# Causal attention: the minima of two heads subtracted on GpSimd, one exponential for both on ScalarE, and the token addition next to VectorE's output copy

## The chip, the cores and the metric

The kernel runs on one core of one Trainium2 chip. The metric is the device time of one execution in microseconds. Three runs of the kernel before took 1391.19, 1392.87 and 1395.86 us; the median is 1392.87 us. All stages of the kernel run one after the other in one launch, with a barrier of all engines between stages; the change touches the first stage alone.

## The reference, cut to what matters

The input is x, 16 batches of 256 tokens of width 128. The program computes four layers, each added to its input: a causal attention with a bias by distance (stage a), a mixture of experts, a rotary attention, and the mixture of experts once more. Stage a is:

```python
h = layernorm(x)
q, k, v = (h @ W).reshape(b, n, 16, 8).transpose(0, 2, 1, 3)   # for Wq, Wk, Wv: 16 heads of 8
sim = einsum('bhid,bhjd->bhij', q, k) * 8 ** -0.5 + bias[bucket(j - i)]
sim = where(j > i, -big, sim)
out = einsum('bhij,bhjd->bhid', softmax(sim), v)
x = x + out @ Wo + bo
```

Because of the mask only 384 of the 512 columns of a head's scores are computed: queries 0 to 127 see 128 keys, queries 128 to 255 see 256.

## The kernel before, in words

Stage a is `causal_attention`, L89 to L564. A batch has 16 heads in GROUPS = 4 groups of GH = 4 heads. One batch and group is here called a unit, and there are 64. A unit is written g0, g1, g2 or g3 by its group. The heads of a unit are numbered 0 to 3. Head i has its own PSUM bank S[i] for the scores and its own bank K[i] for its transposed probabilities.

Each engine runs a list written out by hand (`stepper`, L135: batch 0, a loop over two batches at a time, the last batch, and one trailing step for work that lags). Engines meet through semaphores. In unit u the lists are:

- TensorE (L332 to L375): the scores of unit u (`scores`, L275), which need every score bank of unit u-1 read by VectorE (`mx`). Then probabilities times values of unit u-2 (`attend_v`, L286), which need all four copies of its transposed probabilities (`pta` from ScalarE, `ptv` from VectorE). Then preparation: in g0 the transposed tokens of the next batch, in g1 its projections to queries and keys, in g2 the turned-back output and the values, in g3 the output projection (`project_out`, L317). Then the transposes of unit u-1 in the order head 1, (the turned output `turn_o` of unit u-2, L304), head 3, head 2, head 0. Head 2 in g3 waits for `x_done`, because the output projection lies in its bank K[2].
- VectorE (L538 to L563): for each head two instructions of `add_bias` (L483). They take the scores from PSUM, change their sign, add the bias, write `prob` in SBUF and take the minimum along the row into `shift`. After heads 0 and 1 it copies the output of unit u-2 (`copy_o`, L492; it lets `turn_o` go). Then, in g0, the low part of the transposed tokens (`low_x`, L470). Then head 2, `normalise` of unit u-2 (L498, needs `turn_o`), in g3 the addition of the projected output to the tokens (L557, in bank K[2]), head 3, and the copies of the transposed probabilities of heads 1 and 0 of unit u-1 (`copy_p`, L511).
- ScalarE (L428 to L449): for each head two exponentials (`exps`, L408; L411 for 128 columns, L412 for 256), each with its row's minimum as bias and scale -1, in place in `prob`. The order is head 0, a preparation copy, heads 1 and 2, the copies of heads 3 and 2 of unit u-1 (L419), head 3.
- GpSimd (L182 to L243): once a batch `lanes_of_q` (L219, a product of 1024 columns) and `prep_n` (L203, three operations of 256 columns). It has no part in a unit.

`prob` has two sets of buffers, for even and odd units; so has `prob_t`.

Of the kernel before, what the change touches and what calls it, by code (L numbers as in the profile page):

```python
# [15 lines left out]
NB = 16  # L16
# [72 lines left out]
def causal_attention(nc, ctx, x, ident, x_in, wq, wk, wv, wo, bo, rel_emb, buckets, lanes):  # L89
# [7 lines left out]
    def sb(name, shape, dt=F32):  # L97
# [17 lines left out]
    prob = [sb(f"prob{n}", [128, CAUSAL]) for n in range(2 * GH)]  # L115
# [12 lines left out]

    names = ("w_loaded rel_loaded hot_loaded lane_loaded x0_loaded x_loaded bo_loaded w_split dist_done dist_copied dist_stored "
             "bias0 bias1 bias2 bias3 v_cleared prep mv veps gated rstd xc xn xt xth xtl xb qk qks qm v vs "  # L130
             "sc mx ex tr1 tr3 trh tr pta ptv ot ots on norm o of ofs wo x_done msk")
    s = ctx.enter_context(semaphores(nc, "a_", names))
    LOOPS = (NB - 2) // 2

# [47 lines left out]
    @blk.gpsimd  # L182
    def _(pool):
        nc.gpsimd.memset(rel[32:64, :], -BIG).then_inc(s["msk"], 1)
        pool.wait_ge(s["msk"], 1)
        nc.gpsimd.memset(consts[:, 0:1], EPS)
        nc.gpsimd.memset(consts[:, 1:2], -0.5).then_inc(s["v_cleared"], 1)
        for u in range(2):
            nc.gpsimd.memset(v_pad[u][:, :, :, 0:DH], 0.0)
            nc.gpsimd.memset(v_pad[u][:, :, :, DH + 1:LANE], 0.0)  # L190
            last = nc.gpsimd.memset(v_pad[u][:, :, :, DH:DH + 1], 1.0)
        last.then_inc(s["v_cleared"], 1)
        pool.wait_ge(s["v_cleared"], 2)

        def deviations(tiles, batches, count):

            two = lambda c: consts[:, c:c + 1].broadcast_to([128, tiles.stop - tiles.start])
            pool.wait_ge(s["mv"], batches)
            nc.gpsimd.tensor_tensor(rstd[:, 0, tiles], mv[:, tiles, 1], two(0), ALU.add).then_inc(s["veps"], 1)
            pool.wait_ge(s["veps"], count)  # L200
            nc.gpsimd.tensor_tensor(rstd[:, 1, tiles], rstd[:, 0, tiles], two(1), ALU.pow).then_inc(s["rstd"], 1)

        def prep_n(b):  # L203
            tiles = bass.ds(2 * b, NH)
            per_token = lambda of: of.rearrange("p (t a) -> p t a", a=1).broadcast_to([128, NH, D])
# [12 lines left out]

        def lanes_of_q(b, par):  # L219
            pool.wait_ge(s["qks"], b + 1)  # L220
            if not (isinstance(b, int) and b < 2):
                pool.wait_ge(s["sc"], GROUPS * (b - 1))
            nc.gpsimd.tensor_tensor(q_lane[par][:, :, :],  # L223
                                    qk[par][:, 0:N].rearrange("p (a n) -> p a n", a=1).broadcast_to([128, GROUPS, N]),
                                    lane[:, :].rearrange("p (g a) -> p g a", a=1).broadcast_to([128, GROUPS, N]),
                                    ALU.mult).then_inc(s["qm"], 1)

        deviations(slice(0, NH), 1, 1)
        prep_n(0)
# [5 lines left out]
        lanes_of_q(1, 1)  # L235
        prep_n(2)
        with pool.Fori(0, (NB - 4) // 2) as i:
            for u in range(2):
                lanes_of_q(2 * i + 2 + u, u)
                prep_n(2 * i + 3 + u)  # L240
        lanes_of_q(NB - 2, 0)
        prep_n(NB - 1)
        lanes_of_q(NB - 1, 1)  # L243

    @blk.tensor
    def _(pe):
# [38 lines left out]

        def attend_v(b, par, g):  # L286
            unit = GROUPS * b + g
            pe.wait_ge(s["pta"], 2 * unit + 2)
            pe.wait_ge(s["ptv"], 2 * unit + 2)
            if g == 0:  # L290
                pe.wait_ge(s["vs"], b + 1)
            for kt, cols, src in ((0, slice(0, 256), slice(0, 256)), (1, slice(128, 256), slice(256, CAUSAL))):
# [4 lines left out]

        def transpose_p(b, g, i):
            for c in range(3):
                last = nc.tensor.transpose(K[i][:, 128 * c:128 * c + 128], prob[GH * (g % 2) + i][:, 128 * c:128 * c + 128],  # L300
                                           ident[:, :])
            return last

# [28 lines left out]
        def iteration(b, par, attend, prep):  # L332
            for g in range(GROUPS):
# [5 lines left out]
                if m is not None:  # L339
                    attend_v(*m)  # L340
                elif n is not None and not first(b):
                    pe.wait_ge(s["pta"], 2 * unit - 2)
                if g == 0 and prep:
                    transpose_x(b + 1)
                if g == 1 and prep:
# [5 lines left out]
                if g == 3 and last_batch is not None:  # L351
                    project_out(b - 1)
                if n is not None:
                    need(pe, s["ptv"], 2 * unit - 2)
                    pe.wait_ge(s["ex"], GH * (unit - 1) + 2)
                    transpose_p(n[0], n[2], 1).then_inc(s["tr1"], 1)
                if m is not None:
                    turn_o(m[0], m[2])
                if n is not None:
                    pe.wait_ge(s["ex"], GH * unit)  # L360
                    transpose_p(n[0], n[2], 3).then_inc(s["tr3"], 1)
                    if g == 0 and prep:
                        pe.wait_ge(s["xtl"], b + 2)
# [15 lines left out]
    def _(act):  # L379
# [26 lines left out]
            nc.scalar.copy(of_t[:, :], K[2][:, 0:N]).then_inc(s["ofs"], 1)  # L406

        def exps(b, g, i):  # L408
            at = GH * (g % 2) + i
            act.wait_ge(s["mx"], GH * (GROUPS * b + g) + i + 1)  # L410
            nc.scalar.activation(prob[at][:, 0:128], prob[at][:, 0:128], ACT.Exp, bias=shift[:, at, 0:1], scale=-1.0)  # L411
            nc.scalar.activation(prob[at][:, 128:CAUSAL], prob[at][:, 128:CAUSAL], ACT.Exp, bias=shift[:, at, 1:2],  # L412
                                 scale=-1.0).then_inc(s["ex"], 1)

        def copy_p(b, g, i, done):
            unit = GROUPS * b + g
            act.wait_ge(s[done], unit + 1)
            need(act, s["ot"], unit - 1)
            nc.scalar.copy(prob_t[g % 2][1][:, i % 2, :], K[i][:, 0:CAUSAL]).then_inc(s["pta"], 1)  # L419

        high_x(0)
        copy_qk(0, 0)
# [4 lines left out]

        def iteration(b, par, attend, prep):  # L428
            for g in range(GROUPS):
                if attend:  # L430
                    exps(b, g, 0)
                if g == 0 and prep:
                    high_x(b + 1)
                if g == 1 and prep:
# [4 lines left out]
                    copy_back(b - 1)  # L439
                if g == 2 and prep:  # L440
                    copy_v(b + 1, 1 - par, K[2])
                if attend:
                    exps(b, g, 1)
                    exps(b, g, 2)
                if (n := behind(b, par, g, 1)) is not None:
                    copy_p(n[0], n[2], 3, "tr3")
                    copy_p(n[0], n[2], 2, "trh")
                if attend:
                    exps(b, g, 3)  # L449
        stepper(iteration, act)  # L450

    @blk.vector
    def _(dve):
# [28 lines left out]

        def add_bias(b, g, i):  # L483
            at = GH * (g % 2) + i
            nc.vector.tensor_tensor_reduce(out=prob[at][:, 0:128], in0=S[i][:, 0:128], in1=bias[:, g, i, 128:256],
                                           scale=-SCALE, scalar=BIG, op0=ALU.add, op1=ALU.min,
                                           accum_out=shift[:, at, 0:1])
            nc.vector.tensor_tensor_reduce(out=prob[at][:, 128:CAUSAL], in0=S[i][:, 128:CAUSAL], in1=bias[:, g, i, :],  # L488
                                           scale=-SCALE, scalar=BIG, op0=ALU.add, op1=ALU.min,
                                           accum_out=shift[:, at, 1:2]).then_inc(s["mx"], 1)  # L490

# [46 lines left out]
        def iteration(b, par, attend, prep):  # L538
            for g in range(GROUPS):
# [4 lines left out]
                    add_bias(b, g, 1)  # L544
                if m is not None:
                    copy_o(m[0], m[2])
                if g == 0 and prep:
                    low_x(b + 1)
                if attend:
                    add_bias(b, g, 2)  # L550
                if m is not None:
                    normalise(*m)
                if g == 3 and not first(b):
                    dve.wait_ge(s["wo"], b)
                    dve.wait_ge(s["xb"], b)
                    tiles = bass.ds(2 * (b - 1), 2)
                    nc.vector.tensor_tensor(x[:, tiles, :], x[:, tiles, :], K[2][:, 0:N].rearrange("p (t d) -> p t d", t=NH),  # L557
                                            ALU.add).then_inc(s["x_done"], 1)
                if attend:
                    add_bias(b, g, 3)  # L560
                if n is not None:
                    copy_p(n[0], n[2], 1, "tr1")
                    copy_p(n[0], n[2], 0, "tr")  # L563
        stepper(iteration, dve)  # L564

# [1094 lines left out]
```

## Time and profile before

| quantity | value |
|---|---|
| median of three runs | 1392.87 us |
| the profiled execution | 1390.2 us |
| its span in the trace | 1388.4 us |
| TensorE matmul busy | 1231.9 us, 89% of the span |
| VectorE busy | 989.8 us, 71% |
| ScalarE busy | 773.5 us, 56% |
| GpSimd busy | 632.6 us, 46% |
| stage a | from the start to about 339 us |

Shares of the span are means over stages that have different limits. Stage a has to be read by itself. In the rows below PE is TensorE's matmuls, PEld its weight loads (both are given for the same instruction, and the start of the load is where the instruction leaves the queue), DVE is VectorE, ACT is ScalarE and POOL is GpSimd. An instruction's duration is longer than the distance to the next one on its engine, because neighbours overlap; the distance is what it costs a full engine.

### The profile page before, as it was taken

Reading aid. Unit: us, or ns where it says so; the run is one execution under the profiler, and the core shown is the slowest. Engines: PE = TensorE matmul, PEld = TensorE weight load, DVE = VectorE, ACT = ScalarE, POOL = GpSimd, SP = SyncE. Lnnn points to the kernel's source line nnn. Section 1 sums busy time; section 2 is a strip of 40 time slices with the busy share of each in tenths; the row PEclk is TensorE's granted clock in tenths of the full one; section 3 lists DMA queues with packets and bytes.
Section 4 is the critical chain, followed back from the end, with each engine's and each line's share of the span. In section 5 each row is a group of like instructions: output and inputs, shape, how many; then the busy total and the mean of one; then the engine's idle time right before and its main releaser. Section 6 shows DMA issues by size and latency. Waiting matters only on the chain. (4 is left out here: it accounts for less than half of the span.)

```text
span 1388.4 us, 38564 instructions
## 1 busy us (share of the span) xinstructions
PE 1231.9 (89%) x13002; PEld 994.3 (72%) x13002; DVE 989.8 (71%) x3163; ACT 773.5 (56%) x2274; POOL 632.6 (46%) x713
## 2 busy tenths in 40 slices
PE   2999888996958998699999999999999997949996
PEld 1666666664954888578887888787887876936886
DVE  4888888887767448587777777777777764766456
ACT  1888888885325330566666666666666662316320
POOL 4222211211315220587777777777777763305210
PEclk9999999998978999899999999999999998969998
DMA  5000000000001210200000000000000000001302
GB/s 135 6 1 0 0 0 0 0 0 17 1 0 39 88 57 4 78 2 2 1 0 1 0 1 0 1 0 1 0 0 0 0 1 17 0 24 42 91 28 63
DMA packets 31650, 24.50 MB, mean 18 GB/s; under 512 B 3803, under 2 KB 29948, under 8 KB 31548
## 3 DMA queue, kind: packets, MB, share of 16 engines
q1 hardware_dynamic: 29020, 20.16, 5.0%
q10 hardware_dynamic: 2528, 3.15, 0.9%
q8 instruction: 44, 0.72, 0.2%
q14 instruction: 58, 0.48, 0.1%
HBM read 21.00 MB, written 2.29 MB: 17 GB/s over the span
## 5 line engine op out<-in xcount | busy, mean ns | idle before, releaser
L1424 ACT ACTIVATE b_prob<-b_S,b_shift 128x256 f32<-128x256 f32 x512 | 236.9, 481 | 197.7 <-DVE b_shift L1490 197.7
L1227 POOL TENSOR_TENSOR b_prob<-b_prob,b_r_sum 128x512 f32<-128x512 f32 x256 | 260.7, 1039 | 129.1 <-DVE b_r_sum L1497 128.7
L1490 DVE TENSOR_REDUCE b_shift<-b_S 128x2 f32<-128x512 f32 x256 | 158.9, 682 | 63.0 <-PE b_S L1304 62.9
L1313 PE MATMUL b_K<-identity,b_prob 128*128 128x128 f32 x1024 | 134.1, 277 | 8.2 <-DVE b_o_t L1509 3.4
L300 PE MATMUL a_K<-identity,a_prob 128*128 128x128 f32 x768 | 118.2, 279 | 14.8 <-DVE tokens L557 9.4
L223 POOL TENSOR_TENSOR a_q_lane<-a_qk,a_lane 128x1024 f32<-128x1024 f32 x16 | 30.3, 1893 | 217.1 <-ACT a_qk L393 217.1
L1313 PEld LDWEIGHTS b_K<-identity,b_prob 128*128 128x128 f32 x1024 | 111.6, 141 | 23.0 <-issue 14.5
L412 ACT ACTIVATE a_prob<-a_prob,a_shift 128x256 f32<-128x256 f32 x256 | 127.8, 499 | 0.0
L1328 PE MATMUL b_K<-b_prob_t,b_v 128*64 128x256 f32 x1024 | 124.6, 385 | 1.8 <-DVE b_prob_t L1502 1.8
L411 ACT ACTIVATE a_prob<-a_prob,a_shift 128x128 f32<-128x128 f32 x256 | 103.3, 403 | 38.7 <-DVE a_shift L488 27.2
L1424 ACT ACTIVATION_READ_ACCUMULATOR b_prob<-b_S,b_shift 128x1 f32 x512 | 108.5, 212 | 0.0
L488 DVE CUSTOM_DVE_ANT_0 a_prob<-a_S,a_bias 128x256 f32<-128x256 f32 x256 | 107.3, 419 | 0.0
L300 PEld LDWEIGHTS a_K<-identity,a_prob 128*128 128x128 f32 x768 | 85.4, 141 | 30.1 <-DVE tokens L557 13.0
L1328 PEld LDWEIGHTS b_K<-b_prob_t,b_v 128*64 128x64 f32 x1024 | 68.3, 136 | 50.1 <-issue 20.6
L1502 DVE COPY b_prob_t<-b_K 128x512 f32<-128x512 f32 x128 | 88.1, 688 | 16.9 <-PE b_K L1313 9.0
L1038 DVE TENSOR_TENSOR f_e_hid<-f_e_act_g,f_e_U 128x512 f32<-128x512 f32 x64 | 44.0, 688 | 70.6 <-ACT f_e_act_g L1015 70.6
L1304 PE MATMUL b_S<-b_rot 32*128 32x256 f32 x1024 | 85.7, 404 | 4.1 <-ACT b_prob L1424 3.4
L1015 ACT ACTIVATE f_e_act_g<-f_e_G 128x512 f32<-128x512 f32 x64 | 38.3, 598 | 86.2 <-PE f_e_U L1068 86.2
L1221 POOL TENSOR_TENSOR b_rot<-b_scaled,b_turned 128x512 f32<-128x512 f32 x64 | 81.7, 1276 | 8.4 <-POOL b_turned L1218 6.0
L887 POOL TENSOR_TENSOR f_w_w_lo<-f_w_w_in,f_w_w_hi 128x512 fp32r<-128x512 f32 x32 | 41.0, 1285 | 93.3 <-ACT f_w_w_hi L883 93.3
L1218 POOL TENSOR_TENSOR b_turned<-b_swapped,b_turn_s 128x512 f32<-128x512 f32 x64 | 82.5, 1289 | 0.8 <-DVE b_swapped L1484 0.6
L1278 PE MATMUL b_K<-b_xt_hi,b_w_hi 128*128 128x256 f32 x252 | 78.4, 311 | 2.5 <-DVE b_xt_lo L1477 2.5
(220 smaller groups left out, 3227.6 us busy)
## 6 DMA issues: line engine op xcount, KB each, us to landing
f_w_w_in<-wg SPq DMA_DIRECT2D x32, 128.0 KB, 2.2
f_w_w_in<-wu SPq DMA_DIRECT2D x32, 128.0 KB, 2.1
f_w_w_down<-wd SPq DMA_DIRECT2D x32, 128.0 KB, 2.1
out<-tokens SPq DMA_DIRECT2D x1, 2048.0 KB, 8.7
a_bias<-a_bias_by_distance SPq DMA_DIRECT2D x32, 32.0 KB
a_bias<-a_bias_by_distance ACTq DMA_DIRECT2D x32, 32.0 KB
b_w_in<-b_wqk SPq DMA_DIRECT2D x1, 768.0 KB, 5.1
b_w_in<-b_wv SPq DMA_DIRECT2D x1, 512.0 KB
```

What stands on the lines that cost most here:

```text
L300: last = nc.tensor.transpose(K[i][:, 128 * c:128 * c + 128], prob[GH * (g % 2) + i][:, 128 * c:128 * c + 128], ident[:, :])
L411: nc.scalar.activation(prob[at][:, 0:128], prob[at][:, 0:128], ACT.Exp, bias=shift[:, at, 0:1], scale=-1.0)
L412: nc.scalar.activation(prob[at][:, 128:CAUSAL], prob[at][:, 128:CAUSAL], ACT.Exp, bias=shift[:, at, 1:2], scale=-1.0).then_inc(s["ex"], 1)
L488: nc.vector.tensor_tensor_reduce(out=prob[at][:, 128:CAUSAL], in0=S[i][:, 128:CAUSAL], in1=bias[:, g, i, :], scale=-SCALE, scalar=BIG, op0 ...
L1218: nc.gpsimd.tensor_tensor(turned[:, :], swapped[g % 2][:, :], turn_s[:, :], ALU.mult).then_inc(s["tu"], 1)
L1227: nc.gpsimd.tensor_tensor(prob[at][:, :, :], prob[at][:, :, :], r, ALU.mult).then_inc(s["scaled"], 1)
L1304: last = nc.tensor.matmul(S[i][:, N * t:N * t + N], of[rows, g, 128 * t:128 * t + 128], of[rows, g, N:W], start=(part == 0), stop=(part == 1))
L1313: last = nc.tensor.transpose(K[i][:, N * kt + 128 * t:N * kt + 128 * t + 128], prob[at][:, t, 128 * kt:128 * kt + 128], ident[:, :])
L1328: last = nc.tensor.matmul(K[0][DH * e:DH * e + DH, N * p:N * p + N], v[par][:, kt, DH * h:DH * h + DH], prob_t[GH * (g % 2) + i][:, kt, :] ...
L1424: last = nc.scalar.activation(prob[at][:, t, :], S[i][:, N * t:N * t + N], ACT.Exp, bias=shift[:, at, t:t + 1], accum_out=total[:, at, t:t ...
L1490: nc.vector.tensor_reduce(shift[:, at, :], S[i][:, :].rearrange("p (t k) -> p t k", t=NH), AX.X, ALU.max, negate=True).then_inc(s["mx"], 1)
L1502: nc.vector.tensor_copy(prob_t[GH * (g % 2) + i][:, :, :], K[i][:, :].rearrange("p (k q) -> p k q", k=NH)).then_inc(s["ptv"], 1)
```

## The change: what it does

`prob` becomes two tiles of four heads, one for each parity, so that heads 0 and 1 of a unit lie side by side. A new GpSimd function, `below`, waits for the minima of heads 0 and 1 and subtracts them in place, with one operation for the 128 columns of both heads and one for the 256 columns. ScalarE then takes both heads (768 columns) in one exponential with scale -1 and no bias from `shift`; heads 2 and 3 are as before. ScalarE also takes the copy of head 1 from VectorE, now first in its list, and the new exponential stands behind the copies of unit u-1. GpSimd's list is now written by unit: `below` in each, `lanes_of_q` for the next batch in g2, `prep_n` for the batch after that in g3. VectorE's token addition in g3 moves from behind `normalise` to right behind `copy_o`.

```diff
+        def below(b, g):
+            unit = GROUPS * b + g
+            pool.wait_ge(s["mx"], GH * unit + 2)
+            for cols, t in ((slice(0, 128), 0), (slice(128, CAUSAL), 1)):
+                two = prob[g % 2][:, 0:2, cols]
+                last = nc.gpsimd.tensor_tensor(two, two, shift[:, GH * (g % 2):GH * (g % 2) + 2, t:t + 1].broadcast_to(
+                    [128, 2, cols.stop - cols.start]), ALU.subtract)
+            last.then_inc(s["less"], 1)
...
+        def iteration(b, par):
+            for g in range(GROUPS):
+                below(b, g)
+                if g == 2 and not (isinstance(b, int) and b + 1 >= NB):
+                    lanes_of_q(b + 1, 1 - par)
+                if g == 3 and not (isinstance(b, int) and b + 2 >= NB):
+                    prep_n(b + 2)
...
         def attend_v(b, par, g):
-            pe.wait_ge(s["pta"], 2 * unit + 2)
-            pe.wait_ge(s["ptv"], 2 * unit + 2)
+            pe.wait_ge(s["pta"], 3 * unit + 3)
+            pe.wait_ge(s["ptv"], unit + 1)
...
                 if n is not None:
-                    need(pe, s["ptv"], 2 * unit - 2)
-                    pe.wait_ge(s["ex"], GH * (unit - 1) + 2)
+                    need(pe, s["pta"], 3 * unit - 3)
+                    need(pe, s["ptv"], unit - 1)
+                    pe.wait_ge(s["ex01"], unit)
                     transpose_p(n[0], n[2], 1).then_inc(s["tr1"], 1)
...
-                    pe.wait_ge(s["ex"], GH * unit)
+                    pe.wait_ge(s["ex"], 2 * unit)
                     transpose_p(n[0], n[2], 3).then_inc(s["tr3"], 1)
...
+        def exps_of_two(b, g):
+            act.wait_ge(s["less"], GROUPS * b + g + 1)
+            two = prob[g % 2][:, 0:2, :]
+            nc.scalar.activation(two, two, ACT.Exp, scale=-1.0).then_inc(s["ex01"], 1)
...
         def iteration(b, par, attend, prep):
             for g in range(GROUPS):
-                if attend:
-                    exps(b, g, 0)
                 if g == 0 and prep:
                     high_x(b + 1)
...
+                n = behind(b, par, g, 1)
+                if n is not None:
+                    copy_p(n[0], n[2], 1, "tr1")
                 if attend:
-                    exps(b, g, 1)
                     exps(b, g, 2)
-                if (n := behind(b, par, g, 1)) is not None:
+                if n is not None:
                     copy_p(n[0], n[2], 3, "tr3")
                     copy_p(n[0], n[2], 2, "trh")
                 if attend:
+                    exps_of_two(b, g)
                     exps(b, g, 3)
...
                 if m is not None:
                     copy_o(m[0], m[2])
+                if g == 3 and not first(b):
+                    dve.wait_ge(s["wo"], b)
+                    dve.wait_ge(s["xb"], b)
+                    tiles = bass.ds(2 * (b - 1), 2)
+                    nc.vector.tensor_tensor(x[:, tiles, :], x[:, tiles, :], K[2][:, 0:N].rearrange("p (t d) -> p t d", t=NH),
+                                            ALU.add).then_inc(s["x_done"], 1)
                 if g == 0 and prep:
                     low_x(b + 1)
                 if attend:
                     add_bias(b, g, 2)
                 if m is not None:
                     normalise(*m)
-                if g == 3 and not first(b):
...
                 if attend:
                     add_bias(b, g, 3)
                 if n is not None:
-                    copy_p(n[0], n[2], 1, "tr1")
                     copy_p(n[0], n[2], 0, "tr")
```

## Rows read from the trace of the kernel before

**Rows 1.** Busy time by engine, batches 2 to 7: PE, PEld, DVE, ACT, POOL, clock, DMA.
```profile
65.96:180.30 114.34, 102.87 (x1229) 72.79 (x1225) 100.94 (x541) 96.11 (x264) 22.60 (x24) 1.00 0.00 0
```

**Rows 2.** Waits from 50 to 335 us: us in total, times, longest.
```profile
PEld a_K L294 <- ACT a_prob_t L419: 27.4, 47, 0.9
DVE a_r_sum L502 <- PE a_K L307: 14.0, 43, 0.5
DVE a_xt_lo L473 <- ACT a_xt_hi L387: 3.5, 13, 0.3
```

**Rows 3.** Timeline: start, duration, engine, line; VectorE's mark at the start of units.
```profile
199.31 0.06 DVE L481 MEMSET a_gate<- 1x1 f32 x1 [0.45 <-PE a_S L282]
...
313.54 0.06 DVE L481 MEMSET a_gate<- 1x1 f32 x1
317.68 0.06 DVE L481 MEMSET a_gate<- 1x1 f32 x1
```

**Rows 4.** Timeline of a g2 unit, 188 to 193.2 us, all engines.
```profile
187.65 1.89 POOL L223 TENSOR_TENSOR a_q_lane<-a_qk,a_lane 128x1024 f32<-128x1024 f32 x1 [15.05 <-ACT a_qk L393]
...
188.08 0.39 ACT L411 ACTIVATE a_prob<-a_prob,a_shift 128x128 f32<-128x128 f32 x1
...
188.38 1.02 DVE L515 COPY a_prob_t<-a_K 128x384 f32<-128x384 f32 x2
...
188.52 0.94 PE L282 MATMUL a_S<-a_qk,a_q_lane 32*128 32x128 f32 x16
188.77 0.84 ACT L419 COPY a_prob_t<-a_K 128x384 f32<-128x384 f32 x2
189.50 0.41 ACT L411 ACTIVATE a_prob<-a_prob,a_shift 128x128 f32<-128x128 f32 x1
...
189.54 0.06 DVE L481 MEMSET a_gate<- 1x1 f32 x1
...
189.67 0.86 PE L294 MATMUL a_K<-a_prob_t,a_v_pad 128*32 128x256 f32 x16 [0.21 <-ACT a_prob_t L419]
...
190.64 0.42 DVE L496 COPY a_o_t<-a_K 128x256 f32<-128x256 f32 x1
...
191.60 0.25 PEld L307 LDWEIGHTS a_K<-identity,a_o_t 128*128 128x128 f32 x2
...
192.13 0.21 DVE L502 RECIPROCAL a_r_sum<-a_K 128x8 f32<-128x8 f32 x1 [0.52 <-PE a_K L307]
...
192.37 0.22 DVE L506 TENSOR_TENSOR a_o<-a_K,a_r_sum 128x64 f32<-128x64 f32 x1
...
193.06 1.01 DVE L515 COPY a_prob_t<-a_K 128x384 f32<-128x384 f32 x2
```

**Rows 5.** Timeline of the g3 unit behind it, and the scores after it.
```profile
195.17 0.71 PE L320 MATMUL a_K<-a_w_in,a_of_t 128*128 128x128 f32 x4
...
196.92 0.42 DVE L557 TENSOR_TENSOR tokens<-tokens,a_K 128x256 f32 x1
...
197.39 0.64 PEld L300 LDWEIGHTS a_K<-identity,a_prob 128*128 128x128 f32 x6 [0.88 <-DVE tokens L557]
...
197.81 1.05 DVE L515 COPY a_prob_t<-a_K 128x384 f32<-128x384 f32 x2
...
198.20 0.54 PEld L282 LDWEIGHTS a_S<-a_qk,a_q_lane 32*128 32x128 f32 x16 [0.17 <-issue]
...
199.06 0.59 PEld L294 LDWEIGHTS a_K<-a_prob_t,a_v_pad 128*32 128x32 f32 x16 [0.33 <-issue]
```

**Rows 6.** Single lines: durations in ns, minimum/median/maximum; first and last start.
```profile
L411 ACT ACTIVATE a_prob<-a_prob,a_shift x256: 386/402/423, 29.4 to 329.9; 128x128 f32<-128x128 f32 x128
L412 ACT ACTIVATE a_prob<-a_prob,a_shift x256: 491/497/514, 29.7 to 330.2; 128x256 f32<-128x256 f32 x128
L208 POOL TENSOR_TENSOR a_centred<-tokens,a_mv x16: 612/613/614, 9.4 to 284.7; 128x256 f32 x12, 128x256 f32<-128x256 f32 x4
L1227 POOL TENSOR_TENSOR b_prob<-b_prob,b_r_sum x256: 1032/1040/1045, 576.9 to 1148.2; 128x512 f32<-128x512 f32 x128
```

More of the change, by code:

```diff
@@ L114, in causal_attention @@
     v_pad = [sb(f"v_pad{u}", [128, NH, H, LANE]) for u in range(2)]
-    prob = [sb(f"prob{n}", [128, CAUSAL]) for n in range(2 * GH)]
+    prob = [sb(f"prob{n}", [128, GH, CAUSAL]) for n in range(2)]
     shift = sb("shift", [128, 2 * GH, 2])
@@ L130, in causal_attention @@
              "bias0 bias1 bias2 bias3 v_cleared prep mv veps gated rstd xc xn xt xth xtl xb qk qks qm v vs "
-             "sc mx ex tr1 tr3 trh tr pta ptv ot ots on norm o of ofs wo x_done msk")
+             "sc mx less ex01 ex tr1 tr3 trh tr pta ptv ot ots on norm o of ofs wo x_done msk")
     s = ctx.enter_context(semaphores(nc, "a_", names))
@@ L234, in _ @@
         deviations(slice(2 * NH, NT), NB, 3)
-        lanes_of_q(1, 1)
-        prep_n(2)
+        def iteration(b, par):
[5 more added lines that the diff above has]
+                    prep_n(b + 2)
+        iteration(0, 0)
         with pool.Fori(0, (NB - 4) // 2) as i:
             for u in range(2):
[L239 to L243, printed above, removed]
+                iteration(2 * i + 1 + u, (1 + u) % 2)
+        for b in range(NB - 3, NB):
+            iteration(b, b % 2)
     @blk.tensor
@@ L299, in transpose_p @@
             for c in range(3):
-                last = nc.tensor.transpose(K[i][:, 128 * c:128 * c + 128], prob[GH * (g % 2) + i][:, 128 * c:128 * c + 128],
+                last = nc.tensor.transpose(K[i][:, 128 * c:128 * c + 128], prob[g % 2][:, i, 128 * c:128 * c + 128],
                                            ident[:, :])
@@ L341, in iteration @@
                 elif n is not None and not first(b):
-                    pe.wait_ge(s["pta"], 2 * unit - 2)
+                    pe.wait_ge(s["pta"], 3 * unit - 3)
                 if g == 0 and prep:
@@ L408, in exps @@
         def exps(b, g, i):
-            at = GH * (g % 2) + i
+            at, p = GH * (g % 2) + i, prob[g % 2][:, i, :]
             act.wait_ge(s["mx"], GH * (GROUPS * b + g) + i + 1)
-            nc.scalar.activation(prob[at][:, 0:128], prob[at][:, 0:128], ACT.Exp, bias=shift[:, at, 0:1], scale=-1.0)
-            nc.scalar.activation(prob[at][:, 128:CAUSAL], prob[at][:, 128:CAUSAL], ACT.Exp, bias=shift[:, at, 1:2],
+            nc.scalar.activation(p[:, 0:128], p[:, 0:128], ACT.Exp, bias=shift[:, at, 0:1], scale=-1.0)
+            nc.scalar.activation(p[:, 128:CAUSAL], p[:, 128:CAUSAL], ACT.Exp, bias=shift[:, at, 1:2],
                                  scale=-1.0).then_inc(s["ex"], 1)
+        def exps_of_two(b, g):
+            act.wait_ge(s["less"], GROUPS * b + g + 1)
+            two = prob[g % 2][:, 0:2, :]
+            nc.scalar.activation(two, two, ACT.Exp, scale=-1.0).then_inc(s["ex01"], 1)
         def copy_p(b, g, i, done):
@@ L418, in copy_p @@
             need(act, s["ot"], unit - 1)
-            nc.scalar.copy(prob_t[g % 2][1][:, i % 2, :], K[i][:, 0:CAUSAL]).then_inc(s["pta"], 1)
+            nc.scalar.copy(prob_t[g % 2][i // 2][:, i % 2, :], K[i][:, 0:CAUSAL]).then_inc(s["pta"], 1)
         high_x(0)
@@ L484, in add_bias @@
             at = GH * (g % 2) + i
-            nc.vector.tensor_tensor_reduce(out=prob[at][:, 0:128], in0=S[i][:, 0:128], in1=bias[:, g, i, 128:256],
+            nc.vector.tensor_tensor_reduce(out=prob[g % 2][:, i, 0:128], in0=S[i][:, 0:128], in1=bias[:, g, i, 128:256],
                                            scale=-SCALE, scalar=BIG, op0=ALU.add, op1=ALU.min,
                                            accum_out=shift[:, at, 0:1])
-            nc.vector.tensor_tensor_reduce(out=prob[at][:, 128:CAUSAL], in0=S[i][:, 128:CAUSAL], in1=bias[:, g, i, :],
+            nc.vector.tensor_tensor_reduce(out=prob[g % 2][:, i, 128:CAUSAL], in0=S[i][:, 128:CAUSAL], in1=bias[:, g, i, :],
                                            scale=-SCALE, scalar=BIG, op0=ALU.add, op1=ALU.min,
```

5 lines of the change are left out of this document (removed).

## The prediction

> **What bounds the kernel now.** I read the busy table of six whole batches first, then the waits, then the timeline of single units. Six batches take 114.34 us, 19.06 each, and 4.76 a unit [rows 1]. TensorE is busy 90% of that, VectorE 88%, ScalarE 84%, GpSimd 20% at a TensorE clock of 1.00. No engine is full, so the length is set by a loop between engines.
>
> The timeline shows the loop. Let T be VectorE's mark at a unit's start and A the moment when it is through the last `add_bias`, where its first L515 starts. In g2, T = 189.54 and A = 193.06 [rows 4]. TensorE's next scores start at A+0.14 (188.38 to 188.52), and the next T is A+1.16 (188.38 to 189.54) [rows 4]. VectorE's two copies, 1.02 us, lie wholly inside these 1.16 us: they are hidden behind the scores. The rest is T to A. The last batch has units with no preparation at all: 4.14 us from mark to mark (313.54 to 317.68) [rows 3]. That is the loop's floor in this kernel: 1.16 for the turn, about 2.98 for the list. A g2 unit takes 193.06+1.16-189.54 = 4.68, which puts the mark of g3 at 194.22, and the g3 unit takes 199.31-194.22 = 5.09 [rows 3, 4].
>
> What g2 has above the floor is a wait of 0.52 before the reciprocal [rows 4]; such waits come 43 times, 14.0 us in all, three a batch [rows 2]. Followed back: the reciprocal starts 0.53 after `turn_o` (191.60 to 192.13); `turn_o` starts 1.93 after `attend_v` (189.67), with preparation between; and `attend_v` waited for ScalarE's copies, which end at 188.77+0.84 = 189.61 [rows 4]. That wait is the largest on TensorE's side: 47 times, 27.4 us of weight-load idleness [rows 2]. In g3 comes another: head 2's transposes wait 0.88 for the token addition at 196.92. So the scores start at 198.20, 0.39 after A = 197.81 and not 0.14 after, and the next T is A+1.50 [rows 3, 5].
>
> **The change, part by part.**
>
> *VectorE loses a copy.* One of two L515, about 0.47 of its 1.02 us, in each of 64 units: 30 us of busy time. By itself I cost it at nothing, since both copies lie inside the 1.16 us. A bound on the other side: if the copies rather than the scores end the 1.16, up to 0.1 a unit, 6 us, comes back. I take zero.
>
> *GpSimd subtracts.* 2x128 columns and 2x256 columns. The nearest rows have just these sizes and a broadcast operand: 0.61 (L208) and 1.04 (L1227, in place) [rows 6], together 1.65 us a unit. From above, L223 takes 1.89 for 1024 columns [rows 4], and 1.89 for each of the two is 3.8; no row excludes it for a new stride. From below, by that row's rate, 768 columns are 1.4. I take 1.65. GpSimd's load per batch is then 22.60/6 = 3.77 [rows 1] plus 4x1.65 = 10.4 us of some 18. `below` starts when head 1's minimum is out, about T+1.2, and is through at T+2.95. `lanes_of_q` behind it in g2 ends at T+4.9 and is needed for the scores of the next g0, over 3 us later. `prep_n` behind g3's ends some 0.7 us into g0, and its tokens, out halfway, are wanted at T+0.6 of that g0: covered by about 0.6 us.
>
> *ScalarE.* A head costs 0.69 (188.08 to 188.77), a copy 0.36 (two from 188.77 to 189.50) [rows 4]. The two exponentials differ by 95 ns for 128 columns [rows 6], so 768 columns last 0.50+4x0.095 = 0.88 and cost 0.77 on a full engine. From above two heads as before, 1.38; from below, 0.60 if only L411's step for 512 more columns is halved. I take 0.77. A unit goes from 4x0.69+2x0.36 = 3.48 to 2x0.69+0.77+3x0.36 = 3.23, a gain of 0.25. What counts is where the copies lie: no exponential of heads 0 and 1 is left ahead of them.
> The Trainium skill ("ScalarE: Activation LUTs", "What ACT_TABLE_LOAD costs") says that an ACTIVATE with immediate operands takes 186 ns and 0.833 ns a column, and a pointer operand 93 ns more. By it the new exponential would last 0.83, the unit gain 0.05 more, and the sum stay.
>
> *Walk through a unit with the new lists*, in us from its T. `attend_v` can follow the scores by 0.86 (198.20 to 199.06 [rows 5]); scores start at -1.01, so it starts at -0.15 if the copies are there.
> - g2: preparation as before, `turn_o` at -0.15+1.93 = 1.78, reciprocal 2.31, 0.93 from there to A (192.13 to 193.06 [rows 4]): A = 3.24, unit 4.40 (before 4.68).
> - g1: six instead of eight preparation matmuls, some 0.1 us less: `turn_o` 1.67, unit 4.29.
> - g3: wo comes at -0.15+0.86+0.71 = 1.42, when `attend_v` and then L320 are through [rows 4, 5]. Two heads cost 1.10 (189.54 to 190.64 [rows 4]), one 0.55; `copy_o`, of the addition's size, costs what the addition does, 196.92 to 197.81 less one head, 0.34 [rows 5]. So `copy_o` is through at 1.44, the addition at 1.78, head 2 at 2.33, and the reciprocal is at 2.35 without a wait (`turn_o` at 1.6, released by `copy_o`). A = 3.28, unit 4.44. The transposes no longer wait for `x_done`, and the scores follow A by 0.14.
> - g0: the low part instead of the addition, 0.34 as well; it waits for ScalarE's high part 13 times, 0.3 at most [rows 2], since head 0's exponential lay ahead. That is gone, about 0.06 stays: 4.50.
> ScalarE in the same units: g2 runs without a gap from T+1.6 (its preparation copies, 0.54 together), head 1's copy, head 2, two copies: through at 3.9, and the last lands at 4.0. The next `attend_v` wants it at 4.40-0.15 = 4.25. In g0 and g3 head 2's exponential waits for VectorE at 2.43, and the copies land at 3.97 against 4.3. Then the exponential of two to 4.6 (GpSimd through at 2.95, 0.9 before ScalarE asks), head 3 to 5.3, 0.9 into the next unit, before anything there asks for ScalarE.
> TensorE asks for the new `ex01` before head 1's transposes: at T+0.65 in g0, T+1.0 or later elsewhere. It is out at 4.7, T+0.3. Behind that wait stand all transposes and `turn_o`.
>
> Sum: 4.50+4.29+4.40+4.44 = 17.63 against 19.06, 1.43 a batch. Fourteen batches (1 to 14) have the full pattern: 20.0 us. Batch 0, which waits for the bias, and the last one, which is at the floor, give some 0.5 each at g3 and g2: 21 us. The later stages keep their work.
>
> The profiled execution took 1390.2, 2.7 under the median of 1392.87. 1390.2-21 = 1369; set on the median, 1392.9-21 = 1372. I say 1371.
>
> **The rivals.**
> 1. *Only the moved addition pays.* ScalarE's copies still come late, since ScalarE may not start them before head 1's copy and head 2. For it: g1 and g2 have only 0.2 us of cover. Against: its list is 0.25 a unit shorter. With `attend_v` at T+0.13 as now (189.67 against 189.54 [rows 4]), wo is at 1.70 and all that follows in g3 is 0.28 later than above, 4.72 instead of 5.09: 0.37x15 = 6 us, 1387.
> 2. *The wait moves to `ex01`.* If the exponential of two ends 0.35 later than I place it, g0 stalls, at 0.9 later all units, a tenth for a tenth; at 1.2 later the gain is gone: 1390 to 1395. For it: a third engine in the chain, two handovers. Against: 0.9 us of cover ahead of it.
> 3. *GpSimd becomes the bound: slower.* Four `below` and 3.77 have to fit into a batch; over 19.06 they need (19.06-3.77)/4 = 3.8 us each, the upper bound above. From there every 0.1 us costs 6 us; at 4.0, 0.8x15 = 12 us slower, 1405. For it: nothing in stage a shows GpSimd at in-place work beside VectorE. Against: the same sizes elsewhere spread by 13 ns over 256 [rows 6].
> 4. *GpSimd and VectorE shut each other out.* If VectorE stood still for each 1.65 us, less about 0.6 us that it waits anyhow, the unit is 1 us longer than forecast: 1371+64 = 1435. Against: L223 ran from 187.65 to 189.54 across VectorE's copies, which took their usual 1.02 (the other pair 1.01) [rows 4].
> The Trainium skill ("SBUF — State Buffer", "SBUF: two separate sides") makes this an exclusive lock, but only against VectorE operations with two SBUF inputs or in a two-port mode. `add_bias`, the copies and the addition each read PSUM, so by that rule nothing collides; the trace agrees.
>
> **How the numbers follow.** Forecast 62% (own range 1363 to 1379: the 6 us of the copy below, 0.1 us a unit of late copies above). Rival 1, 17%. Rival 2, 8%. Rival 3, 8%. Rival 4, 5%. Range 1362 to 1388, which holds the first two. Faster by over 0.3% (4 us, about what a measurement of this kernel can tell from no change) 0.80, within it 0.07, slower 0.13.
>
> **What would show it.** Right: marks some 17.6 us apart per batch, two POOL operations of about 0.6 and 1.0 a unit, a 768-column exponential near 0.88, TensorE's wait for ScalarE before L294's successor under 5 us, reciprocal waits near 0.2, no wait of the transposes for the addition. Wrong: `below` over 2.5 us, a wait of TensorE for the exponential of two, `attend_v` still behind the copies, or VectorE instructions grown longer beside GpSimd.

## The result and the profile after

The changed kernel takes 1378.7 us (median of four runs, 1374.5 to 1381.6) against 1393.4 for the kernel before beside it: ratio 0.987, interval 0.9834 to 0.9906. Repeated later with four more runs, it was 1376.7 against 1397.7, ratio 0.9857 (0.9829 to 0.9885). The forecast was 1371, the range 1362 to 1388.

The profiled execution took 1380.46 us with a span of 1378.7 (before 1390.2 and 1388.4). The place to look is again stage a. The busy table of six batches of the changed kernel, with the columns of [rows 1]:

```profile
64.25:171.11 106.86, 101.82 (x1229) 72.29 (x1225) 90.96 (x516) 89.93 (x217) 61.12 (x73) 1.00 0.00 0
```

As many matmul records as before, 1229, now take 106.86 us instead of 114.34: 17.81 a batch instead of 19.06. TensorE is busy 95%, VectorE 85%, ScalarE 84%, GpSimd 57%. The groups of GpSimd's instructions from 50 to 310 us and the two new forms by size (count, busy us, mean ns, idle before):

```profile
L233 POOL TENSOR_TENSOR a_prob<-a_prob,a_shift 128x512 f32<-128x512 f32 x59 | 61.5, 1042 | 0.0
L434 ACT ACTIVATE a_prob<-a_prob 128x768 f32<-128x768 f32 x59 | 50.9, 862 | 0.0
L510 DVE CUSTOM_DVE_ANT_0 a_prob<-a_S,a_bias 128x256 f32<-128x256 f32 x234 | 98.2, 420 | 0.0
L233 POOL TENSOR_TENSOR a_prob<-a_prob,a_shift 128x256 f32<-128x256 f32 x59 | 36.3, 615 | 113.8 <-DVE a_shift L510 113.8
```

GpSimd's two operations last 0.615 and 1.042, the exponential of two 0.862, and VectorE's bias step next to them 0.420 (419 ns before): VectorE is not slowed down. (GpSimd's idle time of 113.8 us is its wait for the minima.) The waits from 50 to 320 us, which answer [rows 2]:

```profile
PEld a_K L309 <- ACT a_prob_t L440: 15.0, 41, 0.9
PEld a_K L315 <- DVE a_o L528: 13.2, 28, 0.5
PEld a_K L309 <- DVE a_prob_t L537: 6.6, 20, 0.3
DVE a_r_sum L524 <- PE a_K L322: 4.3, 16, 0.5
```

The wait of `attend_v` for ScalarE's copies went from 27.4 to 15.0 us and not under 5, as the prediction has it (more on this below), the reciprocal's wait from 14.0 to 4.3, and the transposes' wait for the token addition is gone. A g2 unit of the changed kernel in the timeline (start, duration), as in [rows 4], and the g3 unit behind it, as in [rows 5]:

```profile
179.85 0.29 DVE L507 CUSTOM_DVE_ANT_0 a_prob<-a_S,a_bias 128x128 f32<-128x128 f32 x1 [0.42 <-issue]
179.87 0.06 DVE L503 MEMSET a_gate<- 1x1 f32 x1
...
181.13 1.61 POOL L233 TENSOR_TENSOR a_prob<-a_prob,a_shift 128x256 f32<-128x256 f32 x2 [2.66 <-DVE a_shift L510]
...
181.64 0.25 PEld L322 LDWEIGHTS a_K<-identity,a_o_t 128*128 128x128 f32 x2
...
182.17 0.21 DVE L524 RECIPROCAL a_r_sum<-a_K 128x8 f32<-128x8 f32 x1 [0.23 <-PE a_K L322]
...
183.10 0.08 DVE L510 DVE_READ_ACCUMULATOR2_ANT a_shift<- 128x1 f32 x1
183.20 0.86 ACT L440 COPY a_prob_t<-a_K 128x384 f32<-128x384 f32 x2
183.24 0.54 PEld L297 LDWEIGHTS a_S<-a_qk,a_q_lane 32*128 32x128 f32 x16 [0.24 <-DVE a_shift L510]
...
183.93 0.88 ACT L434 ACTIVATE a_prob<-a_prob 128x768 f32<-128x768 f32 x1
184.12 0.59 PEld L309 LDWEIGHTS a_K<-a_prob_t,a_v_pad 128*32 128x32 f32 x16 [0.35 <-ACT a_prob_t L440]
...
184.26 0.06 DVE L503 MEMSET a_gate<- 1x1 f32 x1
...
185.79 0.42 DVE L573 TENSOR_TENSOR tokens<-tokens,a_K 128x256 f32 x1
...
187.61 0.08 DVE L510 DVE_READ_ACCUMULATOR2_ANT a_shift<- 128x1 f32 x1
...
187.77 0.54 PEld L297 LDWEIGHTS a_S<-a_qk,a_q_lane 32*128 32x128 f32 x16 [0.27 <-DVE a_shift L510]
...
188.89 0.06 DVE L503 MEMSET a_gate<- 1x1 f32 x1 [0.55 <-PE a_S L297]
...
189.98 0.37 ACT L403 CAST a_xt_hi<-a_K 128x256 fp32r<-128x256 f32 x1 [0.21 <-PE a_K L270]
```

GpSimd is through at 182.74, and ScalarE takes up its result at 183.93: 1.2 us of cover. `attend_v` starts 0.14 ahead of the mark (184.12, 184.26) instead of 0.13 behind it, the reciprocal 2.30 behind the mark (179.87 to 182.17) instead of 2.59. In g3 the token addition starts 1.53 behind the mark (184.26 to 185.79), not 2.70. A, the moment when VectorE is through its last `add_bias`, is here the start of the last DVE_READ_ACCUMULATOR2_ANT of a unit (183.10 and 187.61): VectorE's one copy does not begin with it any more.

VectorE's marks (the MEMSET at a unit's start) make a good ruler. The mean lengths of the four kinds of unit, from all marks of batches 1 to 14:

| | g0 | g1 | g2 | g3 | batch | last mark |
|---|---|---|---|---|---|---|
| before | 4.85 | 4.44 | 4.68 | 5.08 | 19.05 | 325.97 |
| forecast | 4.50 | 4.29 | 4.40 | 4.44 | 17.63 | |
| changed | 4.53 | 4.28 | 4.40 | 4.60 | 17.80 | 308.07 |

A second and a third trace of the changed kernel have their last marks at 307.57 and 308.14, a second one of the kernel before at 326.16; the mean lengths of the units repeat to 0.01. So stage a gained 17.9 us, known to somewhat under 1: batches 1 to 14 take 266.7 us before and 249.2 after in all these traces, and what differs between traces of one kernel is batch 0 (20.87 to 21.26 in the three of the changed kernel). The profiled executions differ by only 9.7: the stages behind stage a gave back 8.

### The profile page after: what moved, and what is told of

Read it like the earlier page. It is cut to its first block and busy times, and to the rows that moved or that the text cites. A ratio compares the mean times of both kernels' runs of the same rounds, so it can differ in the third digit from the quotient of the medians.

```text
span 1378.7 us, 38534 instructions
## 1 busy us (share of the span) xinstructions
PE 1239.1 (90%) x13002; PEld 1001.2 (73%) x13002; DVE 962.8 (70%) x3099; ACT 757.8 (55%) x2146; POOL 735.8 (53%) x841
## 5 line engine op out<-in xcount | busy, mean ns | idle before, releaser
L233 POOL TENSOR_TENSOR a_prob<-a_prob,a_shift 128x256 f32<-128x256 f32 (+1 forms) x128 | 103.3, 828 | 119.7 <-DVE a_shift L510 119.7
L440 ACT COPY a_prob_t<-a_K 128x384 f32<-128x384 f32 x192 | 85.3, 480 | 8.8 <-PE a_K L315 8.7
L507 DVE CUSTOM_DVE_ANT_0 a_prob<-a_S,a_bias 128x128 f32<-128x128 f32 x256 | 72.5, 283 | 18.9 <-issue 18.9
```

Of the source, the lines that this page charges most:

```text
L233: last = nc.gpsimd.tensor_tensor(two, two, shift[:, GH * (g % 2):GH * (g % 2) + 2, t:t + 1].broadcast_to([128, 2, cols.stop - cols.start]) ...
L440: nc.scalar.copy(prob_t[g % 2][i // 2][:, i % 2, :], K[i][:, 0:CAUSAL]).then_inc(s["pta"], 1)
```

## The experiments

In each of them I read the last mark of stage a first, because single runs of a whole kernel spread over 3 to 12 us and the marks do not. Where it matters the sum of batches 1 to 14 stands beside it, which leaves batch 0 out.

**The moved addition, alone and left out.**

```diff
 e1: the kernel before
+    token addition behind copy_o          (and not behind normalise)
 e2: the changed kernel
-    token addition behind copy_o
+    token addition behind normalise
```

> The kernel before with only the token addition moved to behind the output copy. My account: in g3 the addition no longer comes after normalise, the transposes of head 2 are released earlier and the scores follow A by 0.14; attend_v stays late behind ScalarE's copies, so wo comes at T+1.70 and g3 takes about 4.7 instead of 5.09, the other units keep 4.80/4.44/4.68 or so. The last L481 mark comes 5 to 7 us earlier than 325.97, the time is 5 to 7 us lower (ratio 0.995 to 0.997). Rival, the whole gain of the change is the moved addition: the last mark near 308, ratio 0.987.

> The changed kernel with the token addition back behind normalise: GpSimd's subtraction, the exponential of two and the moved copy stay. My account: g0, g1, g2 as in the changed kernel (4.57, 4.28, 4.39), g3 4.9 instead of 4.62, because head 2's transposes wait for the addition again; last mark near 312 to 313 (changed kernel 308.07, before 325.97), so about 13 us of the 18 us stay. Rival, the addition is what pays: last mark near 320 or later.

Measured, e1: last mark 324.35, units 4.85, 4.44, 4.68, 4.91; 1394.7 against 1397.7 us, ratio 0.9973 (0.9946 to 0.9999). The addition alone gives 1.6 us by the last mark and 2.5 in batches 1 to 14 (264.2 instead of 266.7); batch 0, in which it does not run, is 0.7 us longer than before. Either is less than the 5 to 7 expected. VectorE in e1's g3 unit and the next mark:

```profile
193.82 0.06 DVE L481 MEMSET a_gate<- 1x1 f32 x1
...
195.65 0.42 DVE L551 TENSOR_TENSOR tokens<-tokens,a_K 128x256 f32 x1 [0.30 <-PE a_K L320]
...
197.47 1.02 DVE L515 COPY a_prob_t<-a_K 128x384 f32<-128x384 f32 x2
198.74 0.06 DVE L481 MEMSET a_gate<- 1x1 f32 x1 [0.26 <-PE a_S L282]
```

The addition waits 0.30 for the projected output, since `attend_v` is still late. And from A = 197.47 to the next mark it is 1.27 though nothing holds the scores any more.

Measured, e2: last mark 311.77, units 4.52, 4.28, 4.40, 4.88; ratio 0.9866 (0.9839 to 0.9892). On top of the rest the addition's place is worth 3.7 us (3.9 in batches 1 to 14), and only g3 moves. So one and the same move pays 2.5 or 3.9 us in these batches, by what else is late.

**VectorE keeps the copy of head 1.**

```diff
 e8: the changed kernel
-    ScalarE: copy_p(head 1); pta counts 3 a unit
+    VectorE: copy_p(head 1) ahead of copy_p(head 0); ptv counts 2 a unit
```

> The changed kernel, but VectorE keeps the copy of head 1's transposed probabilities, as in the kernel before, and ScalarE has two copies a unit. My account: VectorE's copy is hidden behind the scores (0.47 us more in a turn of 1.16 us), so stage a keeps nearly its whole gain: last mark 307 to 311. VectorE's second copy ends about 1.05 after A where attend_v wants 1.0, which may cost 0.1 us a unit. Rival, it is VectorE's relief that pays: 0.47 us a unit comes back as length, last mark above 320.

Measured: last mark 315.12, units 4.62, 4.44, 4.51, 4.76; ratio 0.9881 (0.9857 to 0.9904). The move of the copy, which I cost at nothing, is worth 7.0 of the 17.9 us when everything else is changed. The turn in e8:

```profile
182.34 1.02 DVE L534 COPY a_prob_t<-a_K 128x384 f32<-128x384 f32 x2
182.48 0.54 PEld L297 LDWEIGHTS a_S<-a_qk,a_q_lane 32*128 32x128 f32 x16 [0.24 <-DVE a_shift L507]
...
183.43 0.62 PEld L309 LDWEIGHTS a_K<-a_prob_t,a_v_pad 128*32 128x32 f32 x16 [0.41 <-issue]
...
183.51 0.06 DVE L500 MEMSET a_gate<- 1x1 f32 x1
```

The turn from A = 182.34 to the mark is 1.17, as ever: VectorE's copies do not end it. But the second copy ends at 183.36, and `attend_v`, which needs it, starts at 183.43, 1.09 behind A; in the changed kernel it is 1.02. It is 0.08 ahead of the mark instead of 0.14, and at other units later still. By `turn_o` and the reciprocal that passes into the unit's length: 0.09 to 0.16.

**No GpSimd.**

```diff
 e9: the changed kernel
-    GpSimd: below; ScalarE: exps_of_two
+    ScalarE, at the same place: exps(head 0), exps(head 1), two instructions each, from shift
```

> The changed kernel, but heads 0 and 1 are taken by ScalarE with two exponentials each from shift, at the place of the exponential of two; GpSimd subtracts nothing. Separates the place of the exponentials from their price. ScalarE needs 4x0.69+3x0.36+0.33 = 4.17 us a unit of 4.45. My account: the copies still lie early, so attend_v is on time, but heads 0, 1 and 3 end some 0.6 us later, after g2 at T+1.7 of the next unit; g0 and g2 lose 0.1 to 0.4 each. Last mark 311 to 317, so most of the gain is there without GpSimd. Rival, the subtraction on GpSimd is what pays: last mark over 322.

Measured: last mark 313.08, units 4.86, 4.28, 4.40, 4.61; ratio 0.9875 (0.9845 to 0.9904). 12.9 of 17.9 us are there without any subtraction on GpSimd. In batches 1 to 14 what is missing of the full gain, 4.8 of the 5.0, lies in g0 alone:

```profile
191.78 0.06 DVE L503 MEMSET a_gate<- 1x1 f32 x1 [0.54 <-PE a_S L296]
...
192.82 0.50 ACT L427 ACTIVATE a_prob<-a_prob,a_shift 128x256 f32<-128x256 f32 x1
193.22 0.36 ACT L402 CAST a_xt_hi<-a_K 128x256 fp32r<-128x256 f32 x1
...
193.70 0.42 DVE L495 TENSOR_TENSOR a_xt_lo<-a_K,a_xt_hi 128x256 fp32r<-128x256 f32 x1 [0.33 <-ACT a_xt_hi L402]
```

ScalarE's high part starts 1.44 behind the mark, because head 3's exponential of the last unit ran until then; in the changed kernel it is 1.09 (189.98, mark 188.89). In the other units something asks for ScalarE only later. The expectation had g2 suffer too; it did not. No run has the new order of ScalarE's list without the moved copy and the moved addition, so how the 12.9 divide among these three is known only from the other side, by what each costs when it is taken out (7.0 and 3.7).

**GpSimd slower by one and by two operations.**

```diff
 e7: the changed kernel
+    GpSimd, ahead of below's two: the 2x256 subtraction into a tile nobody reads, once (or twice)
```

> The changed kernel with one more GpSimd subtraction of 2x256 columns a unit (about 1.04 us, into a tile that nobody reads) ahead of below's two. In the trace of the changed kernel below is through 1.1 to 1.2 us before ScalarE starts the exponential of two. My account: the added 1.04 and its handover eat just that cover; xn for the next batch comes about 0.3 us too late in g0. Last mark 308 to 314. Rival, GpSimd's time is already on the path: 1.04x60, last mark near 370.

> The same with two more subtractions: below takes about 3.9 us with handovers, GpSimd has 4x3.9+3.8 = 19.4 us a batch, over the changed kernel's 17.8. My account: GpSimd becomes the bound, a batch takes 19.4 to 20, the last mark comes at 330 to 338, later than in the kernel before (325.97), and TensorE waits for the exponential of two. Rival, the chain through ex01 has more cover than I see: last mark under 320.

Measured, one more (a single run, 1375.1 us): last mark 311.04, units 4.69, 4.28, 4.40, 4.60. GpSimd does 1.04 us more in each of 64 units, 67 us, and stage a gets 3.0 longer: 2.2 in batches 1 to 14, all of it in g0, and 0.8 in batch 0. Two more (a single run, 1422.6 us): last mark 352.89, batch 20.64, g0 6.85. The busy table and two waits (60 to 290 us) of the kernel with two:

```profile
65.00:290.00 225.00, 196.14 (x2237) 139.39 (x2235) 166.69 (x943) 166.66 (x394) 199.62 (x220) 0.96 0.00 0
```

```profile
ACT a_prob L439 <- POOL a_prob L238: 43.2, 45, 1.8
PEld a_K L275 <- POOL a_xn L213: 24.2, 11, 2.3
```

GpSimd is the busiest engine, but with 199.62 of 225 not full. The batch is a chain through it: ScalarE waits for the subtraction, and TensorE 2.2 us in each g0 for the next tokens, which stand in GpSimd's queue behind g3's `below`. So it cost more than my sum by load (19.4 to 20 a batch), and the last mark came later than the 330 to 338 expected.

**Two attempts at more.**

```diff
 e10: the changed kernel
+    head 0's last matmul raises a semaphore of its own; VectorE starts head 0 on it
 e12: the changed kernel, g1 and g2
-    transpose_p(head 1); turn_o
+    turn_o; transpose_p(head 1)
```

> The changed kernel with a semaphore of its own for head 0's scores: VectorE starts the bias of head 0 when head 0's matmuls are done and waits for the rest before head 1. Theory: the turn from A to the next T (1.15 us) ends with the scores' arrival, so T comes 0.2 earlier; but in g1 and g2 the reciprocal waits for attend_v's chain and nothing is gained there, in g0 and g3 0.1 to 0.2 each. Last mark 303 to 307 instead of 308.07. Rival, VectorE's own copy ends the turn: no change.

> The changed kernel with turn_o ahead of head 1's transposes in g1 and g2. In the changed kernel the reciprocal of g2 still waits 0.23 and that of g1 0.2, with turn_o at T+1.7 to 1.8 behind head 1's transposes, while copy_o releases it at T+1.6. Theory: up to 0.2 a unit in g2 and 0.1 in g1 come back, but head 1's copy on ScalarE gets 0.1 later and ScalarE's copies then end attend_v's wait; last mark 304 to 308 instead of 308.07. Rival, ScalarE's later copies take all of it or more: 308 to 311.

Measured, e10: last mark 308.20, all units within 0.02 of the changed kernel; ratio 0.983 (0.979 to 0.987), which does not tell it from the changed kernel's 0.9857. The signal of head 0 comes hardly before that of all four (scores to mark 0.98 instead of 1.03 in g0 to g2), and that is lost again behind `attend_v`, which follows the scores and not the mark. A null result.

Measured, e12: last mark 312.89, units 4.53, 4.28, 4.63, 4.70; ratio 0.9891 (0.9864 to 0.9919). Stage a is 4.8 us longer than the changed kernel's, outside both expected ranges. TensorE in its g2 unit and behind it:

```profile
183.91 0.20 PEld L322 LDWEIGHTS a_K<-identity,a_o_t 128*128 128x128 f32 x2
...
184.07 1.47 PEld L315 LDWEIGHTS a_K<-identity,a_prob 128*128 128x128 f32 x12
...
185.71 0.54 PEld L297 LDWEIGHTS a_S<-a_qk,a_q_lane 32*128 32x128 f32 x16 [0.17 <-issue]
```

All twelve loads of the transposes stand behind `turn_o`, and the scores wait for nothing but TensorE itself (0.17 <-issue), 0.4 us behind A. In the changed kernel three of the twelve filled the time in which TensorE waited for `copy_o`. No version tried has a shorter stage a than the changed kernel.

**What happened behind stage a.**

```diff
 e13: the changed kernel
+    GpSimd, behind the last token addition: two products of 1024 columns, 3.8 us in which nothing else runs
 e3, e15: the changed kernel unaltered        e14: the kernel before unaltered
```

> The changed kernel unaltered, for a second trace. Stage a: last mark at 308.1 within 0.3. Theory 1, what stage a gained (17.9 us) is partly given back by the clock granted to TensorE in the first expert stages, and that differs from run to run: the distance from the start of the first expert stage (L670) to the start of the rotary attention differs from the first trace's 244.4 us by several us, together with the granted clock, and the times of the runs spread over some 7 us as before (1374.5 to 1381.6). Theory 2, the give-back is caused by the changed code: the distance is again 244 and the clock in the stretch from stage a's end over 20 us is again near 0.5.

> The changed kernel unaltered, for a third trace. The first two had 244.4 and 239.3 us from the start of the first expert stage to the rotary attention's first exponential, with the clock at half for 18 and 13 us. If that belongs to the kernel, again 239 to 245; if to the run, any value from 234 on.

> The kernel before unaltered, for a second trace. Last mark 325.97 within 0.3. If the difference behind stage a belongs to the kernels, the clock is back at full 10 us behind the start of the first expert stage as in the first trace, and the distance to the rotary attention is 234.6 within 1; if it belongs to the run, these differ by several us.

> The changed kernel with two GpSimd products of 1.89 us behind stage a's last token addition, in which nothing else runs: TensorE's silence between stage a and the first expert stage gets 3.8 us longer. Theory 1 (the clock after the gap comes back at a time that does not shift with the stage's start): the first expert stage starts 3.8 us later and its half-clock stretch is shorter, so the whole gets less than 3 us longer, perhaps nothing. Theory 2 (the half-clock stretch belongs to the start of the stage, whatever came before): the whole gets 3.8 us longer. The spread of single runs is 5 us, so the trace's granted clock in the 25 us behind the start decides.

Measured from the start of the first expert stage to the first exponential of the rotary attention: before 234.6 and 238.4 (e14) us; changed 244.4, 239.3 (e3) and 243.7 (e15). The code of that stretch is the same. The first and the second 10 us of it, kernel before (the number behind the five busy times is the granted clock):

```profile
339.70:349.70 10.00, 4.61 (x20) 3.84 (x20) 5.79 (x29) 2.92 (x5) 5.13 (x13) 0.50 0.20 55
349.70:359.70 10.00, 10.00 (x89) 10.00 (x90) 7.17 (x29) 3.89 (x11) 2.86 (x8) 1.00 0.01 2
```

The changed kernel:

```profile
321.40:331.40 10.00, 4.62 (x20) 3.85 (x20) 5.78 (x29) 2.94 (x5) 5.14 (x13) 0.50 0.18 55
331.40:341.40 10.00, 10.00 (x53) 10.00 (x54) 4.64 (x19) 2.48 (x7) 2.01 (x5) 0.55 0.00 0
```

The first 10 us are alike: little TensorE work, the clock at its lower level of 1.2 GHz. In the second TensorE is busy throughout in both; before it got 2.4 GHz and did 89 matmuls, after it stayed almost wholly at 1.2 GHz and did 53. The third trace of the changed kernel has 0.58 and 55 there, the second trace of the kernel before 0.99 and 88. Such a late return is in all four traces whose expert stage starts at 321.4 to 321.7 us (three of the changed kernel, of which e3 has it earliest, and e10), in e13 (0.78) and in the e7 with two more operations (start at 367.2), and in none of e1, e2, e8, e9, e12, e7 with one more, and the two of the kernel before. e7 with one more operation started that stage 3 us later than the changed kernel (324.4) with the clock back for all of the second 10 us (1.00), and its span was 1373.2, no longer than that of any trace of the changed kernel (1374.0, 1378.7, 1378.9).

The late return is not the whole of the 10 us. The same stretch cut at the experts' first product on VectorE, kernel before and changed kernel:

```profile
339.70:450.40 110.70, 82.94 (x605) 70.11 (x606) 78.08 (x242) 42.33 (x88) 41.02 (x84) 0.84 0.06 16
450.40:574.30 123.90, 110.58 (x1536) 100.05 (x1535) 69.21 (x147) 33.85 (x56) 25.73 (x23) 0.97 0.21 65
...
321.40:436.90 115.50, 86.97 (x605) 74.10 (x606) 77.90 (x242) 42.40 (x88) 41.13 (x84) 0.81 0.05 14
436.90:565.80 128.90, 116.59 (x1533) 104.75 (x1532) 70.03 (x147) 33.83 (x56) 25.76 (x23) 0.90 0.21 64
```

Up to the cut the changed kernel loses 4.8 us, and behind it, more than 110 us from the border, another 5.0 at a clock of 0.90 instead of 0.97. The first part takes 110.5 to 111.5 us in every trace with the clock back 10 us behind the border, 113.2 and 113.3 in e3 and e13, 114.8 to 115.7 in the other late ones: the late return is worth 2 to 5 us. The second part goes from 123.1 to 128.9 us and differs between two traces of one kernel (before 123.9, e14 127.6, both with a prompt return). So the 238.4 of e14 has nothing to do with the border.

e13 does not settle it. Its last mark is at 308.77. Its expert stage starts at 326.2, 4.7 us later than the changed kernel's; its clock comes back earlier but not at once, the stretch is 237.8, and the span of 1376.4 is between those of the changed kernel. That is the expectation of theory 1. But its timed runs give 1382.5 (the changed kernel's one run beside it 1380.8) and ratio 0.9907 (0.9876 to 0.9937) against 0.9857 (0.9829 to 0.9885), which is nearer to theory 2. Theory 2 of e3 (a fixed property of the changed code) is unlikely as it stands, since e3's return was 5 us earlier than the first trace's with the same code. What decides when the clock comes back stays open.

## Why the prediction was right, point by point

- **The loop between VectorE and TensorE, and `attend_v` as the late party: right.** With the copies on time g2 and g1 came out at 4.40 and 4.28 against 4.40 and 4.29 forecast, the reciprocal of g2 at 2.30 against 2.31.
- **g0, 4.50 forecast, 4.53 measured: right**, and e9 shows that it hangs on ScalarE being free for the high part.
- **g3, 4.44 forecast, 4.60 measured: two terms were mis-sized.** The turn into a g0 unit is not 1.16. I put the whole of the 1.50 before [rows 3, 5] down to scores that start late. But from the scores' start to the mark it was 1.11 there (198.20 to 199.31) and 1.02 in g2 (188.52 to 189.54) [rows 4, 5]: it was in my own rows. After the change 187.77 to 188.89 is 1.12 again, and scores start 0.16 behind A = 187.61. From A to the mark it is 1.28 here and 1.26 in the mean of batches 1 to 14. Why the first scores of a batch reach VectorE 0.1 later I did not find. The other 0.06 are in A, which lies 3.34 behind the mark, not 3.28. I let the token addition follow `copy_o`; it starts 1.66 behind `attend_v` in the changed kernel and in e1 alike, where it is seen to wait for the projection, and `attend_v` and the projection are 0.86+0.71 = 1.57 of that. The handover of 0.09 from TensorE to VectorE was missing from my walk.
- **The gain of 21 us, 17.9 measured.** The batch gained 1.25 us and not 1.43, 2.5 us in 14 batches, nearly all of it in g3. Batch 0 and the last one gave 0.4 together and not 1.0; the last one gave nothing, its units take 4.14 to 4.15 as before.
- **"VectorE loses a copy", cost at nothing: wrong.** The copies do not end the turn, in that the step was right. But I asked only who ends the turn. The second copy ends 1.02 behind A, and `attend_v` could start at 1.00 (it follows the scores by 0.86): in the walk through the unit I let it start there without noting that this rests on the copy being gone. So the sum had the gain in it, and the reason given for it was wrong; that the sum came out at this place was luck. e8 sizes it at 7.0 us; the bound I gave for it, 6 us by another mechanism, was near by luck.
- **GpSimd: right.** 0.615 and 1.042 against 0.61 and 1.04. The cover is 1.2 us, 0.9 forecast. e7 shows where it ends: one more operation costs 3.0 us in all, two cost 45. For xn I gave 0.6 us of cover in g0; it ends 0.4 ahead of the mark and TensorE takes it up 0.54 behind it, so it is 0.9. With one more operation it ends 0.6 to 0.7 behind the mark, and that is what breaks first.
- **ScalarE: the price right, the cover not.** 0.862 against 0.88. The part that the subtraction really brings is 5.0 us; the order of ScalarE's list, the moved copy and the moved addition bring the rest. I had not separated them. The last copy of the g2 unit ends at 184.06 (183.20+0.86), 4.19 behind the mark and not 4.0, and `attend_v` starts 0.06 behind it: the 0.25 of cover are gone there, and it costs only 0.02, `attend_v` 0.14 ahead of the mark instead of 0.16.
- **"TensorE's wait for ScalarE under 5 us": a sign badly chosen.** It is 15.0 us in 41 waits, and 6.6 in 20 more for VectorE. These are 0.35 each, and 0.33 stood before `attend_v` in [rows 5] too, where it waited for nothing (`issue`). So most of it is a gap that `attend_v` always has behind the scores, and of the 27.4 us before some 15 (47 times 0.33) were of the same kind.
- **Rival 1** (only the moved addition pays) falls by e1 and e2, and its price of 6 us was too high: 2.5 in batches 1 to 14. It fails at the same two places: the turn of 1.27, and the 0.09 of handover from TensorE to the addition, which I had left out (wo at 1.70 by my sum, the addition at 1.83 behind the mark in e1).
- **Rival 2** falls: ScalarE takes up the subtraction 1.2 us after it is done, and TensorE has no wait for `ex01` among its costly ones.
- **Rival 3**: with two operations more it came true, and worse than its price: with some 3.7 us of operations a unit, where the price was no change at 3.8 and 12 us slower at 4.0, the last mark is 27 us later than before (352.89 against 325.97), as the chain counts before the load does.
- **Rival 4** falls: VectorE's step is 420 ns beside 61 us of GpSimd in 107. The Trainium skill ("SBUF — State Buffer", "SBUF: two separate sides"), by which only VectorE operations with two SBUF inputs or in a two-port mode would collide, agrees here too.
- **"The later stages keep their work": true of the work, not of their time.** The first traces lose 8 us there; the matmuls are the same and the granted clock is lower. The forecast of 1371 is 7.7 under the first median; 3 of these are stage a, and the rest is of the size of the give-back. That the median still lies in the range owes something to the range, which was drawn for other reasons: no term of it was for the clock.

## What to carry to other kernels

When engines at 85 to 95% are tied in a loop, follow one unit and ask of each late instruction which of its several inputs comes last, and which is next to last: here the first was ScalarE's copy and the next, 0.07 us behind the slot, VectorE's, and with the second left in place only 10.9 of the 17.9 us were there. Judge an edit by what it moves out of the way at the moment when somebody waits, not by the busy time it shifts: 106 us of work went to GpSimd, and its share of the gain was 5 of 18. And measure a stage by its own marks: they repeat to 0.6 us where whole runs spread over 7.

## What was not expected of the hardware

The granted clock behind a stage border came back between 10 and 20 us after the border for the same following code (1.00, some 0.8, or 0.50 to 0.6 in the second 10 us). This is worth 2 to 5 us of 1380, and with what the clock does more than 110 us behind the border the stretch differs by up to 10 (234.6 to 244.4): enough to hide or feign a good part of this gain. The late return went with where the border fell in time in the traces here (late in all four that start at 321.4 to 321.7 us), but no run here shows the cause.
